# Edge counts as logarithms in the mask of two graph softmaxes

## What was changed

`absent` becomes, where there is an edge, minus the logarithm of its count: GpSimd clamps the counts to at least 1, ScalarE takes the logarithm in place (four tiles in one instruction, the fifth by itself), and GpSimd subtracts it from `absent`. The exponential then gives count times exponential, and `accum_out` gives its row sum. VectorE's product with the counts goes; VectorE only adds 1e-16 to the sum, in a 125x1 instruction, and TensorE waits for the exponential itself. VectorE's wait for all of `absent` at the layer's start becomes one wait per tile in the first five tiles.

```diff
@@ GpSimd, after the first layer norm's roots
+            for d in range(T):
+                pool.wait_ge(absent_ok, d + 1)
+                pool.tensor_scalar(counts[:, d, :], counts[:, d, :], 1.0, None, ALU.max).then_inc(clamped, 1)
+            for d in range(T):
+                pool.wait_ge(logs_ok, 1 if d < T - 1 else 2)
+                pool.tensor_tensor(absent[:, d, :], absent[:, d, :], counts[:, d, :], ALU.subtract).then_inc(mask_ok, 1)
@@ ScalarE, after the counting loop
+            def logs(d0, d1):
+                act.wait_ge(clamped, d1)
+                act.activation(counts[:, d0:d1, :], counts[:, d0:d1, :], ACT.Ln).then_inc(logs_ok, 1)
+
+            logs(0, T - 1)
             no_edge(T - 1)
+            logs(T - 1, T)
@@ ScalarE, the tiles
                         act.wait_ge(neg_ok, g)
-                        act.activation(zbuf[(g - 1) % 4], zbuf[(g - 1) % 4], ACT.Exp, scale=-1.0,
-                                       bias=negm[:, (g - 1) % 4:(g - 1) % 4 + 1]).then_inc(exp_ok, 1)
+                        q = slice((g - 1) % 4, (g - 1) % 4 + 1)
+                        act.activation(zbuf[(g - 1) % 4], zbuf[(g - 1) % 4], ACT.Exp, scale=-1.0, bias=negm[:, q],
+                                       accum_out=rsum[:, q]).then_inc(exp_ok, 1)
@@ VectorE, the tiles
+                        if g < T:
+                            dve.wait_ge(mask_ok, i + 1)
                         dve.tensor_tensor_reduce(z, z, absent[:, i % T, :], 1.0, 3e38, ALU.add, ALU.min,
                                                  negm[:, g % 4:g % 4 + 1]).then_inc(neg_ok, 1)
@@
                         dve.wait_ge(exp_ok, g)
-                        z, t = zbuf[(g - 1) % 4], (i - 1) % T
                         q = slice((g - 1) % 4, (g - 1) % 4 + 1)
-                        dve.tensor_tensor_reduce(z, z, counts[:, t, :], 1.0, 1e-16, ALU.mult, ALU.add,
-                                                 rsum[:, q]).then_inc(prob_ok, 1)
+                        dve.tensor_scalar(rsum[:, q], rsum[:, q], 1e-16, None, ALU.add).then_inc(sum_ok, 1)
                     if 2 <= i < n_ + 2:
-                        dve.wait_ge(prob_ok, g - 1)
+                        dve.wait_ge(sum_ok, g - 1)
@@
             dve.wait_ge(rows1_in, 64)
-            dve.wait_ge(absent_ok, T)
@@ TensorE, the tiles
-                        pe.wait_ge(prob_ok, before_ + i)
+                        pe.wait_ge(exp_ok, before_ + i)
                         turn(("probT", layer, i - 1), T, zbuf[(before_ + i - 1) % 4])
```

More of the change, by code:

```diff
@@ L337, in gnn_moe_kernel @@
         counted, absent_ok = sem("counted"), sem("absent_ok")
+        clamped, logs_ok, mask_ok = sem("clamped"), sem("logs_ok"), sem("mask_ok")
         oh_used = [sem(f"oh_used{d}") for d in range(T)]
@@ L340, in gnn_moe_kernel @@
         ln_done = {n: sem(f"ln_{n}") for n in ("x0", "n1", "n2")}
-        row_ok, pair_ok, neg_ok, exp_ok, prob_ok = (sem(n) for n in ("row_ok", "pair_ok", "neg_ok", "exp_ok", "prob_ok"))
+        row_ok, pair_ok, neg_ok, exp_ok, sum_ok = (sem(n) for n in ("row_ok", "pair_ok", "neg_ok", "exp_ok", "sum_ok"))
         epi_a, epi_b, epi_c = sem("epi_a"), sem("epi_b"), sem("epi_c")
```

## The program it belongs to

```python
xl = (x @ W).reshape(n, heads, out_ch)
e = jax.nn.leaky_relu(alpha_src[src] + alpha_dst[dst], 0.2)
m = jax.ops.segment_max(e, dst, num_segments=n)
e = jnp.exp(e - m[dst])
s = jax.ops.segment_sum(e, dst, num_segments=n)
alpha = e / (s[dst] + 1e-16)
msg = xl[src] * alpha[:, :, None]
out = jax.ops.segment_sum(msg, dst, num_segments=n)
```

## Baseline

| | |
|---|---|
| time, median of 3 runs | 1123.75 us (1120.61 to 1124.71) |
| profiled execution | 1123.52 us, span 1121.6 us |
| PE, DVE, ACT, POOL busy, whole span | 1042.5, 741.3, 564.8, 157.0 us |
| the same, 148 to 237 us (89 us) | 81.27, 66.95, 47.70, 5.93 us |
| granted TensorE clock, 148 to 237 us | 1.00 |
| chain that ended last, whole span | PE 74%, DVE 13% |

### One profiled run, no edit

The page is one execution under the profiler, slowest core; times in us unless marked ns, Lnnn a source line. Parts: engine busy times, 40 slices in busy tenths (PEclk is TensorE's granted clock), DMA queues, the critical chain, the costliest instruction groups (busy, mean ns, idle before and its releaser), DMA issues.

```text
span 1121.6 us, 19089 instructions
## 1 busy us (share of the span) xinstructions
PE 1042.5 (93%) x6181; PEld 651.5 (58%) x6182; DVE 741.3 (66%) x1334; ACT 564.8 (50%) x754; POOL 157.0 (14%) x175
## 2 busy tenths in 40 slices
PE   5999889997999999989989499999999999999997
PEld 3555557764775775556767345555555555555554
DVE  6667767786547764269976698931119898989511
ACT  2667755530451343168843477721118787777311
POOL 2000000040003531054001201100102020302000
PEclk9999999998999999989999599999999999999999
DMA  8300030004507400030014599950007999999200
GB/s 306 104 0 0 1 113 1 1 1 154 126 1 153 81 6 1 1 109 3 2 61 128 214 388 322 390 214 14 24 0 284 386 362 371 373 363 387 84 17 3
DMA packets 92263, 155.60 MB, mean 139 GB/s; under 512 B 36507, under 2 KB 36587, under 8 KB 92214
## 3 DMA queue, kind: packets, MB, share of 16 engines
q1 hardware_dynamic: 89814, 149.20, 38.5%
q0 software_dynamic: 2400, 5.77, 1.4%
HBM read 153.21 MB, written 7.77 MB: 144 GB/s over the span
## 4 chain that ended last, share of the span: by engine, by line
PE 74%; DVE 13%; issue 5%; DMA 3%; ACT 3%; POOL 1%; DVEq 1%; SPq 0%; ACTq 0%; POOLq 0%
PE psum L1493 31%; PE psum L1742 17%; PE psum L1717 16%; DMA low<-in_L_ffn_W_dram 2%; DVE area L1355 2%; PE psum L1481 2%; PE psum L1531 2%; PE psum L1726 2%; DVE smalls L999 1%; PE psum L1632 1%; DVE area L1326 1%; PE psum L1713 1%; DVE area L1086 1%; ACT area L889 1%; ACT low L896 1%
## 5 line engine op out<-in xcount | busy, mean ns | idle before, releaser
L1493 PE MATMUL psum<-area,low 128*125 128x512 f16 (+4 forms) x1116 | 249.3, 384 | 9.9 <-DVE low L1197 6.0
L1355 DVE TENSOR_TENSOR area<-low,area 128x1536 f16<-128x1536 f32 x144 | 246.0, 1754 | 13.4 <-ACT area L948 13.2
L1717 PE MATMUL psum<-area,low 128*128 128x512 f16 x972 | 220.3, 381 | 0.0
L1742 PE MATMUL psum<-area,low 128*128 128x384 f16 x1296 | 219.3, 328 | 0.0
L948 ACT ACTIVATE area<-low 128x1536 f16<-128x1536 f32 x138 | 200.3, 1484 | 37.6 <-DMA low<-in_L_ffn_W_dram 28.8
L1493 PEld LDWEIGHTS psum<-area,low 128*125 128x125 f16 (+2 forms) x1116 | 144.2, 142 | 105.7 <-issue 59.9
L1493 PE MATMUL psum<-area 125*128 125x64 f16 (+10 forms) x1452 | 195.6, 289 | 9.0 <-DVE area L1326 6.0
L1742 PEld LDWEIGHTS psum<-area,low 128*128 128x128 f16 x1296 | 127.0, 98 | 80.9 <-issue 1.7
L1493 PEld LDWEIGHTS psum<-area 125*128 125x128 f16 (+3 forms) x1452 | 126.8, 122 | 60.8 <-DVE area L1326 12.4
L1717 PEld LDWEIGHTS psum<-area,low 128*128 128x128 f16 x972 | 95.2, 98 | 113.7 <-issue 2.5
L959 ACT ACTIVATE low<-psum 128x512 f32<-128x512 f32 x54 | 31.9, 591 | 158.7 <-PE psum L1717 155.7
(11 more groups left out here) (235 smaller groups left out, 1147.8 us busy)
## 6 DMA issues: line engine op xcount, KB each, us to landing
low<-in_L_ffn_W_dram SPq DMA_DIRECT2D x144, 768.0 KB, 8.2
area<-in_L_gnn_W_dram SPq DMA_DIRECT2D x2, 3072.0 KB, 12.0
area<-in_L_gnn_Wr_dram SPq DMA_DIRECT2D x2, 3072.0 KB, 15.6
low<-in_x_dram SPq DMA_DIRECT2D x10, 336.0 KB
area<-in_L_ffn_Wv_dram SPq DMA_DIRECT2D x6, 384.0 KB, 6.3
area<-in_L_ffn_Wq_dram SPq DMA_DIRECT2D x6, 384.0 KB, 6.9
area<-in_L_ffn_Wk_dram SPq DMA_DIRECT2D x6, 384.0 KB, 6.1
area<-in_L_ffn_Wp_dram SPq DMA_DIRECT2D x2, 1152.0 KB, 6.8
```

The costliest lines, as they stand in the source:

```text
L1355: dve.tensor_tensor(low_, raw_view(u), high_, ALU.subtract).then_inc(low_ok, 1)
L1493: ins = pe.matmul(place(name)[0:parts, at:at + w], left(q), right(q)[:, at:at + w], start=(q == 0), stop=(q == k - 1))
L1717: ins = pe.matmul(psum[:, (c % 2) * BANK:(c % 2 + 1) * BANK], ht[x_][:, k, :], w1_s[c][w_][:, k, :], start=False, stop=(k == KD - 1 and x_ ...
L1742: ins = pe.matmul(psum[:, (4 + q) * BANK:(4 + q) * BANK + D // 2], hidT[c % 2][x_][:, j, :], w2_s[c][w_][:, j, q * D // 2:(q + 1) * D // 2 ...
```

## On the chip

The edit hardly moved the run time (-0.33%).

The changed kernel takes 1117.87 us (median of 20 runs) against 1122.05 us for the kernel before, measured beside it. The ratio of the two is 0.9967, with a 95% interval of 0.9957 to 0.9977: a gain of 0.33%, about 3.7 us. The ratios here compare all fast runs (one run of the kernel before, at 1375.77 us, was slow), so they differ a little from the quotient of two medians, which is 0.9963, or 4.2 us, in this case. The profiled execution has a span of 1115.8 us where the kernel before had 1121.6 us.

What follows compares the result with a forecast made beforehand. The prediction took TensorE to bound the kernel in layer 1; minus 7.7 us of waits, plus 0.5 for logarithms and 1.3 for a table load, about minus 6 us, gave 1117.8 us, range 1114.5 to 1123 us.

Steps and rivals of the forecast that it cites:

- within 0.5%: Whole kernel: outcome class for a time within 0.5% of the kernel before, given chance 0.44; faster by over 0.5% had 0.50.
- What bounds layer 1: Layer 1: TensorE busy 81.3 of 89 us; its 7.7 us idle end at VectorE's product; gain 7.7 us at most.
- The product cost TensorE more than its own 0.8 us: Layer 1 tiles: VectorE's product queues behind the next tile's two passes, so TensorE waits longer than its 0.8 us.
- The cost of the start: Before and at layer 1's first tiles: plus 0.5 us for late logarithms and 1.3 us for a table load.
- late logarithms: Layer 1's start: fifth logarithm ends near 148.6 us, half a microsecond after ScalarE is needed; plus 0.5 us.
- a table load that delays the first transpose: Layer 1's start: a load before the first exponential, at 151.3 us, delays the first transpose by 1.3 us.
- its slower side: Layer 1's start: GpSimd's ten passes take twice as long, masks pace five tiles; start slips some 12 us, about 1128 us.
- Layer 2: Layer 2's tiles: they hang on TensorE, so little is to be had there.

## Looking back

### Why the prediction was right in its direction and wrong in a term

- **The time and the gain.** The prediction gave 1117.8 us, and 1117.87 us was measured. That the two agree so closely is luck. The prediction took about 6 us off 1123.75 us, the median of three runs; over 20 runs the kernel before takes 1122.05 us, and the gain is 0.33%, about 3.7 us. A start that was 1.7 us too high and a gain that was about 2 us too large made up for each other. The direction was right; a gain of this size lies in what was called "within 0.5%".
- **The main cause.** TensorE is released by the exponential and no longer by VectorE's product, which is worth 8.2 us in layer 1; GpSimd's five subtractions take 5.0 us of that back, and the rest of the preparation 0.2 us. That leaves the 3.0 us that layer 1 gained. The next points show each of the three.
- **What bounds layer 1, right.** The prediction said that TensorE bounds layer 1 and that its 7.7 us of idle time there all end at VectorE's product, and put the gain at 7.7 us at most. The stretch of layer 1 is counted here from TensorE's piece of the residual product ahead of the tiles to VectorE's read of the last tile product but one. With the change and none of its preparation (no clamps, logarithms or subtractions, so that the edge counts are left out) it went from 91.44 us to 83.25 us, 8.2 us less, and the kernel took 1112.30 us, ratio 0.9919 (0.9903 to 0.9936). TensorE's waits fell by 7.0 us of these, from 7.7 to 0.7 us; where the other 1.2 us come from is not shown.
- **The product cost TensorE more than its own 0.8 us because it stood behind the next tile's passes, right.** With the product put back on VectorE, 16.1 us of it, but with TensorE released by the exponential, the ratio was 0.9968 (0.9955 to 0.9981) against the changed kernel's 0.9967, and TensorE was busy for 72.00 of the 72 us from 162 us. What counted was who releases TensorE, not how much VectorE does. The queue itself is seen in the kernel before: an exponential that ended at 202.70 us was multiplied only from 203.61 us, for 0.81 us, and the longest of TensorE's six waits was 1.5 us.
- **The cost of the start, the step that failed.** The prediction put it at 1.8 us: 0.5 us for late logarithms and 1.3 us for a table load that delays the first transpose, and nothing for the subtractions. It was 5.2 us, and made of something else. Logarithms, table loads and clamps together cost 0.2 us: the stretch of layer 1 took 83.46 us with them and 83.25 us without. The fifth logarithm ended at 147.33 us and not near 148.6 us, before ScalarE was needed for the tiles. The load before the logarithm (139.63 to 140.91 us) ended while ScalarE still waited for a clamp, until 141.72 us. The load before the exponential begins while ScalarE waits for VectorE anyway (in the kernel before it stood idle for 1.03 us at this place), and TensorE is busy until about 152.9 us with a piece of the residual product.
- **What the start costs in truth: GpSimd's five subtractions beside VectorE.** The prediction had a meeting of the two engines on its slower side only: passes of GpSimd that take twice as long, and masks that come late and set the pace, at 12 us. The masks were never waited for: the first subtraction ended at 148.05 us and VectorE's pass over that mask began at 150.23 us, right behind its pass before. The harm fell on VectorE itself: three of its first four passes took 2.0 to 2.1 us in place of 0.8, which is some 3.7 us more ahead of the second exponential. TensorE then stood still for 3.25 us. With the subtractions alone taken out of the changed kernel, the passes took 0.81 us, the stretch of layer 1 was 5.0 us shorter (83.46 against 88.45 us), and the kernel took 1112.52 us, ratio 0.9923 (0.9899 to 0.9947), against 0.9967 with them.
- **The same from the other side.** The kernel before with one pass and five two-input passes of GpSimd added, and nothing else of the change but the waits for them, was slower: ratio 1.0027 (1.0013 to 1.0040), with VectorE passes of 1.7 and 1.8 us.
- **How the two engines meet.** These are the last four subtractions of the changed kernel:

```profile
148.00 1.53 POOL L600 TENSOR_TENSOR low<-low 125x625 f32<-125x625 f32 x1
149.47 2.08 POOL L600 TENSOR_TENSOR low<-low 125x625 f32<-125x625 f32 x1
151.52 2.07 POOL L600 TENSOR_TENSOR low<-low 125x625 f32<-125x625 f32 x1
153.55 2.07 POOL L600 TENSOR_TENSOR low<-low 125x625 f32<-125x625 f32 x1
```

  VectorE's first four passes ended at 150.20, 152.23, 154.26 and 156.28 us, each 0.66 to 0.68 us after the end of one of these four subtractions (149.53, 151.55, 153.59 and 155.62 us), although three of them had started 1.3 to 1.4 us before that end. The first had only 0.23 us of a subtraction left before it, and took 0.90 us. So a pass got done only once the subtraction was over, and the subtraction behind it took 2.07 us in place of 1.52: they took turns. The two passes that were held in the kernel before with GpSimd's passes added ended 0.66 and 0.67 us after the end of one. The Trainium skill says in SBUF — State Buffer, section "SBUF: two separate sides", that VectorE and GpSimd share a pair of ports as an exclusive lock, that the one that starts first keeps it for its whole instruction, and that a VectorE instruction with two SBUF inputs is caught in it against a GpSimd instruction that reads SBUF. These rows agree: both kinds of VectorE pass read two tensors in SBUF, and each ended only behind a subtraction. By that rule a pass behind a whole subtraction would take up to 2.3 us, an estimate from the 1.5 and 0.8 us of the rows; 2.0 to 2.1 us were measured, a little less.
- **The clock, not in the prediction.** Behind the wait of 3.25 us the granted clock of the changed kernel was 0.83 from 157 to 159 us, 0.50 from 159 to 161 us (1.2 GHz in place of 2.4) and 0.82 from 161 to 163 us:

```profile
158.78 3.86 PE L1507 MATMUL psum<-area 125*125 125x256 f32 x10 [0.68 <-ACT area L751]
```

```profile
157.00:159.00 2.00, 1.03 (x6) 0.84 (x7) 1.97 (x8) 2.00 (x5) 0.00 (x0) 0.83 0.00 0
159.00:161.00 2.00, 2.00 (x5) 1.59 (x6) 1.54 (x3) 1.80 (x4) 0.00 (x0) 0.50 0.00 0
161.00:163.00 2.00, 2.00 (x11) 1.72 (x10) 0.50 (x5) 0.00 (x0) 0.00 (x0) 0.82 0.00 0
```

  Ten matmuls of a tile's product took 3.86 us there, and 2.42 us at full clock without the subtractions. Some 1.4 us of the 5.0 us are this, an estimate from these two rows; another 3.3 us are TensorE's waits, 4.3 us in all with the subtractions and 1.0 us without. Waits of up to 1.5 us in the kernel before left the clock at 1.00.
- **Layer 2, right.** Its tiles stayed with TensorE: from 330 to 361 us it was busy for 30.61 of 31 us before, and from 326 to 357 us for 30.61 of 31 us after.

### What to carry to other kernels

Before a pass goes to an idle engine, look at what the other engines do in the microseconds in which it will run: GpSimd was free here, but its two-input passes stood in the way of VectorE, which was on the path. A wait for one step in an engine's queue also costs what stands ahead of that step, so count the saving of an earlier release from the end of the true input (here the exponential) and not from the duration of the step that goes. Price a table load by the wait it can hide in: placed ahead of a wait for another engine it made the exponential 0.3 us later and not 1.28 us.

### What had not been expected of the hardware

- GpSimd's two-input passes over 625 columns raised VectorE's two-input passes from 0.80 us to 2.0 to 2.1 us, and were themselves raised from 1.52 us to 2.07 us. The shorter instruction lost more by share. A pass of VectorE that met only the end of a subtraction took 0.90 us.
- A lone clamp of GpSimd is enough: each of the four that ran in the counting loop caught one of VectorE's two-input passes over 256 columns (0.91 to 0.92 us in place of 0.42). The others that began while a clamp ran kept their time.

```profile
70.31 0.42 DVE L1084 CUSTOM_DVE_ANT_0 low<-area 125x256 f32<-125x256 f32 x1
...
70.66 0.92 DVE L1084 CUSTOM_DVE_ANT_0 low<-area 125x256 f32<-125x256 f32 x1
...
71.51 0.41 DVE L1084 CUSTOM_DVE_ANT_0 low<-area 125x256 f32<-125x256 f32 x1
```

  These are VectorE's rows of the changed kernel beside a clamp that ran from 70.37 to 72.39 us. The first of them started ahead of the clamp; of the four that started during it, at 70.66, 71.51, 71.85 and 72.20 us, only the first was held, and for 0.5 us. The Trainium skill describes a lock for a whole instruction in SBUF — State Buffer, section "SBUF: two separate sides". By it the pass would have been held to the clamp's end; spans on GpSimd are rough, but the passes that ran at 0.41 us meanwhile do not fit, and the measurement decides.
- In the changed kernel one idle stretch of 3.25 us on TensorE was followed by a granted clock of 0.50 from 159 to 161 us. In the kernel before with GpSimd's passes added one of 3.37 us (and one of 1.50 us after it) was followed by 0.50 from 157 to 161 us. That is 1.2 GHz in place of 2.4. Waits of up to 1.5 us alone left it at 1.00 in the kernel before.
- Logarithm and exponential took two further table loads of 1.28 us each, one before the first logarithm and one before the first exponential. The Trainium skill, in ScalarE: Activation LUTs, section "Table sets: the hidden batching unit", names a set that holds both and counts one load for a logarithm followed by an exponential. Here the trace shows two, and the measurement decides.
